# Attention exponentials transposed in 32x32 blocks, product with v on 32x32 array tiles

### What does this kernel compute?

```python
# x: (8, 256, 256); 8 heads of 128 from 2 latent kv groups of 32
x = x + attn(layernorm(x))        # causal: softmax(q k^T * scale) v, then wo
x = x + xattn(layernorm(x), ctx)  # 16 heads, 77 keys, then relu MLP 256-512-256
x = x + ffn(x)                    # bitlinear 256-1024, exact gelu, bitlinear 1024-256
# attn: scores = q k^T * scale, causal; probs = softmax(scores); y = probs v; y @ wo
# bitlinear(x, w, b): xn = rmsnorm(x); s = 127 / max|xn| per row
#   xq = round(xn * s) / s ; wq = ternary(w) ; xq @ wq + b
```

### What does the change do?

`sa_tr` and `sa_copy` go. A and B exponentials of one r lie in one tile `a_s` (384 columns for each c), and `sa_T`, four times an element, transposes it on VectorE, SBUF to SBUF, within blocks of 32x32. `so_pv` contracts 32 keys at a time: 104 matmuls of an element on 32x32 tiles of the array, with 128 or 64 moving columns, into `quad`, which it now shares in turn with the scores. v has to lie on each group of 32 partitions: `sp_v4` stores it to DRAM and loads it four times. `so_y` is one operation for both halves. `f2_hq` of elements 0 to 6 moves from VectorE to ScalarE. The queues of all engines are reordered.

```diff
-        a_sA = sb("a_sA", [P, 4, KC, P])
-        a_sB = sb("a_sB", [P, 4, KC, T])
-        a_p = sb("a_p", [P, KC, 4, 3, P])
+        a_v4 = [sb(f"a_v4{n}", [P, TT * Q4, 2 * L]) for n in range(2)]
+        a_s = sb("a_s", [P, 4, KC, P + T])
+        a_t = sb("a_t", [P, 4, KC, P + T])
...
 QUAD_EMPTIED = {
     ("sa", "suA"): ("dve", ("mkA",)),
     ("sa", "suB"): ("act", ("exB01", "exB11", "exB21", "exB31")),
+    ("so", "pv"): ("dve", ("y",)),
...
+            def sp_v4(i):            # queue of SP
+                sp.wait_ge(*sp_.after("act", "v", i))
+                sp.dma_start(vrows[i].rearrange("(t p) l -> p t l", p=P), a_v[i % 2][:, :, :]).then_inc(st_v, 16)
+                sp.wait_ge(st_v, 16 * (i + 1))
+                sp.wait_ge(*so.after("pe", "pv", i - 2))
+                for a in range(4):
+                    sp.dma_start(a_v4[i % 2][a * L:(a + 1) * L, :, :].rearrange("p (t b) l -> p t b l", t=TT),
+                                 vrows[i].rearrange("(t b p) l -> p t b l", t=TT, b=Q4)).then_inc(ld_v4[i % 2], 16)
...
             def sa_exp(i, u, r):     # ScalarE
-                act.wait_ge(*sa.after("pe", f"tr{u}{r // 2 if u == 'A' else r}", i - 1))
+                act.wait_ge(*sa.after("dve", f"T{r}", i - 1))
-                    nc.scalar.activation(s[:, r, c, :], scores, ACT.Exp, bias=nm[:, r, c:c + 1],
+                    nc.scalar.activation(a_s[:, r, c, keys], scores, ACT.Exp, bias=nm[:, r, c:c + 1],
...
-            def sa_copy(i, u, n):    # ScalarE
-                act.wait_ge(*sa.after("pe", f"tr{u}{n}", i))
-                for c in range(KC):
-                    act.wait_ge(*so.after("pe", f"pv{c}", i - 1))
-                dst, src = transposed_scores(i, u, n)
-                nc.scalar.activation(dst, src, ACT.Copy).then_inc(sa.sem["act"], 1)
...
+            def f2_hq(i, t):         # ScalarE, elements 0 to 6
+                act.wait_ge(*f2.after("act", f"ssq{t}", i))
+                act.wait_ge(*f2.after("pool", f"hqs{t}", i))
+                act.wait_ge(*f2.after("pe", f"hT{t}", i - 1))
+                nc.scalar.activation(f_hq[:, t, :], f_h[:, t, :], ACT.Copy, bias=ROUND16, scale=f_s[:, 15, t:t + 1]).then_inc(f2.sem["act"], 1)
...
+            def sa_T(i, r):          # VectorE
+                for u in ("A", "B"):
+                    dve.wait_ge(*sa.after("act", f"ex{u}{r}1", i))
+                dve.wait_ge(*so.after("pe", "pv", i - 1))
+                nc.vector.transpose(a_t[:, r, :, :].rearrange("p c k -> p (c k)"), a_s[:, r, :, :].rearrange("p c k -> p (c k)")).then_inc(sa.sem["dve"], 1)
...
-                nc.vector.tensor_tensor(a_y[:, c, :], bank("so", f"pv{c}", i)[:, 0:T], a_rd[:, c, :], op=ALU.mult).then_inc(so.sem["dve"], 1)
+                nc.vector.tensor_tensor(by_quadrant(a_y), quad[:, :, 0:T // Q4 * KC].rearrange("p a (n k) -> p a n k", k=L), by_quadrant(a_rd),
+                                        op=ALU.mult).then_inc(so.sem["dve"], 1)
...
-            def sa_tr(i, u, n):      # TensorE
-                for b in range(4):
-                    last = nc.tensor.transpose(dst[:, b * P:(b + 1) * P], src[b], ident[:, :])
...
-            def so_pv(i, c):
-                for t in range(TT):
-                    for r in range(4):
-                        last = mm(dst[r * L:(r + 1) * L, t * P:T], v[:, t, group(r) * L:(group(r) + 1) * L], a_p[:, c, r, 2 * t:2 + t, :],
-                                  start=t == 0, stop=t == TT - 1)
+            def so_pv(i):            # TensorE
+                if quads.emptied("so", "pv", i):
+                    pe.wait_ge(*quads.emptied("so", "pv", i))
+                pe.wait_ge(ld_v4[i % 2], 64 * (i // 2 + 1))
+                for r in range(4):
+                    pe.wait_ge(*sa.after("dve", f"T{r}", i))
+                for b in range(2 * Q4):
+                    kt, kq = divmod(b, Q4)
+                    for a in range(kq if kt else 0, Q4):
+                        for r in range(4):
+                            rows, cols = slice(a * L, (a + 1) * L), slice(r * L, (r + 1) * L)
+                            v = a_v4[i % 2][rows, b, group(r) * L:(group(r) + 1) * L]
+                            p = a_t[rows, r, :, :].rearrange("p c (t k) -> p c t k", t=3)
+                            y = quad[cols, a, 0:KC * TT * L].rearrange("p (c t k) -> p c t k", c=KC, t=TT)
+                            if kt == 0 and b <= a:
+                                last = mm(y, v, p[:, :, 0:TT, b * L:(b + 1) * L], start=b == 0, stop=False)
+                            else:
+                                last = mm(y[:, :, 1, :], v, p[:, :, 1 + kt, kq * L:(kq + 1) * L], start=False, stop=kt == 1 and kq == a)
```

More of the change, by code:

```diff
@@ L37 @@
[L37 to L41, removed]
@@ L442, in decoder_kernel @@
         ld_sh = sem("ld_sh")
+        ld_v4 = [sem(f"ld_v4{n}") for n in range(2)]
+        st_v = sem("st_v")
         ld_q = [sem(f"ld_q{c}") for c in range(KC)]
@@ L747, in _ @@
-            xp_b2(0)
-            pro_t1()
-            xs_split(1, 0)
-            sp_norm(5)
-            sp_rstd(6)
-            xs_split(1, 1)
             xp_rstd(2)
             xp_norm(2)
+            xs_split(1, 0)
+            xs_split(1, 1)
+            sp_rstd(6)
+            sp_norm(6)
+            f1_quant(0, 0)
+            xs_split(2, 0)
+            f1_scale(0, 0)
+            pro_t1()
+            sp_rstd(7)
+            f1_quant(0, 1)
             xp_b2(1)
-            f1_quant(0, 1)
@@ L799, in _ @@
+            f1_quant(2, 1)
+            f2_scale(1, 1)
+            xs_split(4, 0)
+            xs_split(4, 1)
+            xp_b2(4)
             xp_rstd(5)
             xp_norm(5)
+            f1_scale(2, 1)
+            f1_b2(2)
+            f2_rms(2, 0)
             f1_quant(3, 0)
+            f2_quant(2, 0)
+            xs_split(5, 0)
+            xs_split(5, 1)
+            f1_scale(3, 0)
+            f2_rms(2, 1)
+            xp_b2(5)
             f1_quant(3, 1)
-            xs_split(5, 0)
@@ L1131, in _ @@
+            xs_exp(0, 1, 3)
             xs_exp(0, 1, 0)
             xs_exp(0, 1, 2)
+            sa_exp(3, "A", 1)
+            xp_q(1)
             sa_exp(3, "A", 2)
-            xs_exp(0, 1, 1)
-            xs_exp(0, 1, 3)
-            xp_q(1)
-            sp_k(4)
+            f2_pre(1)
             xm_relu(0, 0)
+            xs_mT(1, 0)
+            sa_exp(3, "A", 3)
+            xp_xT(2)
+            sp_xT(5)
+            xp_q(2)
+            sa_exp(3, "B", 0)
+            sa_exp(3, "B", 2)
@@ L1171, in _ @@
-            sa_copy(3, "A", 0)
-            sp_q(5)
+            sp_xT(6)
+            sp_k(5)
+            xs_exp(1, 1, 3)
+            xs_exp(1, 1, 0)
+            xs_exp(1, 1, 1)
+            xs_exp(1, 1, 2)
+            f1_gelu(0, 0)
+            f2_ssq(0, 0)
+            so_rd(3)
+            sa_exp(4, "A", 2)
+            f1_qT(0, 1)
+            sp_q(6)
+            sa_exp(4, "B", 2)
+            sa_exp(4, "B", 0)
+            sa_exp(4, "B", 3)
+            sa_exp(4, "B", 1)
+            sp_k(6)
@@ L1219, in _ @@
+            f2_hT(0, 0)
+            f1_qT(1, 1)
+            sp_v(5)
+            sa_exp(5, "B", 3)
+            sp_q(7)
+            sa_exp(5, "B", 0)
+            sa_exp(5, "B", 2)
+            sa_exp(5, "B", 1)
+            sa_exp(5, "A", 3)
+            xp_xT(3)
             sa_exp(5, "A", 0)
-            sa_copy(5, "B", 1)
             sa_exp(5, "A", 1)
             sa_exp(5, "A", 2)
-            sa_exp(5, "A", 3)
+            f1_qT(1, 0)
+            xp_q(3)
             f1_gelu(1, 1)
+            f2_ssq(1, 1)
@@ L1236, in _ @@
-            sp_xT(7)
-            sa_copy(5, "B", 2)
+            sp_v(6)
+            f1_qT(2, 0)
+            f2_hq(1, 1)
             xs_mT(3, 1)
-            sa_copy(5, "B", 0)
-            sp_v(5)
+            f2_hq(1, 0)
             sp_k(7)
-            so_rd(5)
-            f2_ssq(1, 0)
-            sa_copy(5, "B", 3)
-            sa_copy(5, "A", 0)
+            f1_pre(0)
+            f2_hT(1, 1)
+            f1_gelu(2, 0)
+            f2_pre(3)
             xs_mT(4, 0)
+            xs_exp(3, 1, 0)
@@ L1287, in _ @@
-            sa_copy(6, "B", 1)
-            sa_copy(6, "B", 0)
-            sa_copy(6, "A", 0)
-            so_rd(6)
-            f1_pre(2)
+            xm_relu(3, 1)
+            sp_v(7)
+            f1_qT(3, 0)
+            f1_pre(2)
+            xm_relu(4, 0)
+            f1_pre(3)
+            f2_hq(2, 0)
+            so_rd(6)
+            f1_gelu(2, 1)
+            f1_pre(4)
             xs_mT(5, 0)
+            f2_ssq(2, 1)
             f2_pre(4)
-            f2_ssq(2, 1)
-            f2_ssq(2, 0)
+            sa_exp(7, "A", 1)
@@ L1336, in _ @@
+            xs_mT(6, 0)
+            f1_qT(4, 0)
+            xm_relu(5, 0)
+            f2_pre(5)
+            xs_exp(6, 0, 0)
+            xs_exp(6, 0, 1)
+            xs_exp(6, 0, 3)
+            xs_exp(6, 0, 2)
+            xs_mT(6, 1)
+            f1_qT(4, 1)
+            so_rd(7)
             f2_ssq(3, 0)
```

(374 more changed lines are left out.)

1325 lines of the change are left out of this document (478 added, 847 removed).

### Where does the old version spend its time?

The page is one execution under the profiler, slowest core; times in us unless marked ns, Lnnn a source line. Parts: engine busy times, 40 slices in busy tenths (PEclk is TensorE's granted clock), DMA queues, the critical chain, the costliest instruction groups (busy, mean ns, idle before and its releaser), DMA issues.

```text
span 299.8 us, 9750 instructions
## 1 busy us (share of the span) xinstructions
PE 283.1 (94%) x3458; PEld 228.7 (76%) x3470; DVE 224.0 (75%) x423; ACT 237.7 (79%) x641; POOL 173.0 (58%) x368
## 2 busy tenths in 40 slices
PE   7897999999999999999999999999999999999664
PEld 6465777787888887779798888788878877788443
DVE  1149758585765655999948888898687979999994
ACT  0669988977289578999998769997888798698682
POOL 8234058154746691387745584526538878767861
PEclk9999999999999999999999999999999999999999
DMA  7999100000000000000000000000000000010012
GB/s 212 343 366 357 57 1 3 2 0 2 3 3 3 2 2 2 1 2 2 1 21 20 3 2 20 2 4 2 17 3 3 8 12 2 2 38 20 20 52 70
DMA packets 12103, 12.67 MB, mean 42 GB/s; under 512 B 1685, under 2 KB 11289, under 8 KB 12057
## 3 DMA queue, kind: packets, MB, share of 16 engines
q1 hardware_dynamic: 10648, 11.40, 11.6%
q10 hardware_dynamic: 1408, 0.67, 0.8%
HBM read 9.96 MB, written 2.10 MB: 40 GB/s over the span
## 4 chain that ended last, share of the span: by engine, by line
PE 71%; POOL 9%; DVE 7%; issue 6%; DMA 3%; ACT 2%; SPq 1%; DVEq 0%; POOLq 0%; ACTq 0%
PE bank L1947 8%; PE bank L2141 8%; PE bank L2150 7%; PE bank L2029 7%; PE quad L2114 5%; PE bank L2132 5%; PE quad L2008 4%; PE bank L1953 4%; PE quad L2091 3%; PE bank L2041 3%; PE bank L2170 3%; DMA xres<-in_x 3%; PE bank L2189 2%; PE bank L1941 2%; PE bank L1980 2%
## 5 line engine op out<-in xcount | busy, mean ns | idle before, releaser
L964 ACT ACTIVATE c_p<-quad 77x512 f32<-77x512 f32 x64 | 33.8, 596 | 7.3 <-PE quad L2118 7.3
L927 ACT ACTIVATE a_p<-bank 128x512 f32<-128x512 f32 x48 | 27.2, 608 | 7.7 <-PE bank L2029 7.4
L918 ACT ACTIVATE a_sB<-quad,a_nmB 128x256 f32<-128x256 f32 x64 | 29.8, 491 | 4.2 <-DVE a_nmB L1454 4.1
L2141 PE MATMUL bank<-c_y,xw_s 128*128 128x128 f32 x256 | 32.0, 278 | 0.4 <-DVE c_y L1520 0.4
L2141 PEld LDWEIGHTS bank<-c_y,xw_s 128*128 128x128 f32 x256 | 30.1, 192 | 1.4 <-issue 1.0
L2150 PE MATMUL bank<-xw_s,c_h 128*128 128x256 f32 x128 | 30.8, 383 | 0.0
L1501 DVE TENSOR_REDUCE c_nm<-quad 128x16 f32<-128x1232 f32 x16 | 23.0, 1436 | 7.6 <-PE quad L2091 7.3
L2150 PEld LDWEIGHTS bank<-xw_s,c_h 128*128 128x128 f32 x128 | 23.2, 190 | 3.1 <-ACT c_h L973 0.2
L1604 DVE SCALAR_TENSOR_TENSOR f_h<-bank,f_s,fb_s 128x512 f32<-128x512 f32 x28 | 20.4, 743 | 6.9 <-PE bank L2170 4.1
L918 ACT ACTIVATE a_sA<-a_mA,a_nmA 128x128 f32<-128x128 f32 x64 | 25.2, 411 | 0.0
L973 ACT ACTIVATE c_h<-bank,xb_s 128x128 f32<-128x128 f32 x64 | 18.3, 374 | 7.1 <-PE bank L2141 7.1
(11 more groups left out here) (167 smaller groups left out, 778.1 us busy)
## 6 DMA issues: line engine op xcount, KB each, us to landing
out<-f_o SPq DMA_DIRECT2D x16, 128.0 KB, 1.7
xres<-in_x SPq DMA_DIRECT2D x1, 1536.0 KB, 10.0
c_p<-in_wqT SPq DMA_DIRECT2D x2, 512.0 KB, 7.0
c_p<-in_wo SPq DMA_DIRECT2D x1, 1024.0 KB, 9.7
f_h<-in_fw1T SPq DMA_DIRECT2D x1, 1024.0 KB, 12.2
fw_t<-in_fw2T SPq DMA_DIRECT2D x1, 1024.0 KB, 11.2
xw_s<-in_xw SPq DMA_DIRECT2D x2, 512.0 KB, 9.4
fb_s<-in_fb SPq DMA_DIRECT2D x1, 512.0 KB, 6.4
```

The costliest lines, as they stand in the source:

```text
L918: nc.scalar.activation(s[:, r, c, :], scores, ACT.Exp, bias=nm[:, r, c:c + 1], accum_out=a_sum[:, qt, c, r:r + 1]).then_inc(sa.sem["act"], 1)
L927: nc.scalar.activation(dst, src, ACT.Copy).then_inc(sa.sem["act"], 1)
L964: nc.scalar.activation(c_p[0:M, :, qt * P:(qt + 1) * P].rearrange("p (c j g) t -> p c j g t", c=KC, g=Q2)[:, :, j, :, :], quad[0:M, j, :]. ...
L2141: last = mm(bank("xm", f"w1{t}", i)[:, m * P:(m + 1) * P], xw1_s[:, c, m * P:(m + 1) * P], c_y[:, t, c, :], start=c == 0, stop=c == KC - 1)
```

### How long did it take before?

| | |
|---|---|
| median of three runs | 301.73 us |
| profiled execution, its span | 299.8 us |
| PE busy, instructions | 283.1 us (94%), 3458 |
| PE weight loads | 228.7 us (76%), 3470 |
| DVE busy | 224.0 us (75%), 423 |
| ACT busy | 237.7 us (79%), 641 |
| POOL busy | 173.0 us (58%), 368 |
| chain that ended last | PE 71%, POOL 9%, DVE 7%, issue 6%, DMA 3%, ACT 2% |
| granted TensorE clock | 1.00 in every stretch asked for |
| `so_pv`, L2041: 256 moving columns x128, 128 moving columns x128 | 10.1 us and 6.5 us busy |
| `f2_ssq`, L1010: ScalarE pass over 128x1024 f32 x16 | 1055 ns of one |

### What did the forecast say?

TensorE was taken to bound the kernel, as far as VectorE keeps up: 301.7 us, minus 19 us of TensorE load (45 removed, 26 added), plus 4.5 us given back to waits, about 287 us, 8 in 10 between 278 and 297.

### Did it help?

The edit cost 6.8% of the run time.

The changed kernel is slower: 322.01 us (four runs, 320.4 to 323.38) against 301.52 us before, a ratio of 1.068 (95% interval 1.064 to 1.072). The forecast was 287 us, between 278 and 297.

What follows compares the result with a forecast made beforehand.

Steps and rivals of the forecast that it cites:

- TensorE bounds the kernel, VectorE nearly full: From 120 to 180 us TensorE is busy 59.89 of 60 us; VectorE has 246 us of work in some 265.
- The give-back of 4 to 5 us: Part of TensorE's 19 us gain lost to waits for VectorE and waits from sharing quad between scores and product.
- ScalarE gets lighter, to 225 us: ScalarE loses 27.2 us of copies and gets 14 passes of about 1.06 us, 15 us.
- Removed from TensorE: 45 us: Transposes, 18.5 + 9.8 = 28.3 us, and the old product with v, 10.1 + 6.5 = 16.6 us, go.
- Added to TensorE: 26 us (21 to 29): New product with v: 832 small matmuls, priced from rows at 35 and 25 ns each.
- the 35 ns that were read from the kernel before: Price per small matmul, from a row of 17.8 us for 512 that also use part of the array.
- So TensorE loses 19 us: TensorE's load falls by about 19 us, from 283 to about 264, after removals and the new product.
- v over DRAM comes ahead of its use: Sending v over DRAM costs a few us of latency, but before the product needs it.
- The way to slower: the small matmuls don't overlap, 308 us: Small matmuls cost 55 ns or more, 46 us in all; VectorE's extra 22 us adds waits. Any slowdown over 0.3%: 0.12.

### Why was the prediction wrong?

The forecast was 287 us (278 to 297) with a chance of 0.84 of faster; measured were 322.0 us against 301.5, 6.8% slower.

**The main cause of the loss** is a mechanism that the prediction didn't have. The new product with v is a burst of 416 TensorE instructions an element (104 float32 matmuls, two passes through the array each, with as many weight loads) in 2.70 us, and the instructions don't come in that fast. At six of the eight products TensorE stands still for 1.1 to 1.7 us ("holes", put down to no engine and no transfer) from about when a 16 KB block of instructions lands, 8.2 us in all; and the clock falls to one half behind four of these holes, for 17.1 us, which costs 8.5 us more. Together 16.7 of the 20.5 us by which the kernel got slower. Four runs carry the holes. With the same product in bfloat16, half the instructions, the holes and the mid-kernel falls went and the kernel took 294.6 us, 2.2% under the kernel before (some 15 of the 27 us between it and the changed kernel are saved passes, not holes or clock). With each bfloat16 matmul issued twice, the number of instructions back at 416, the holes were back (12.0 us) and the time was 325.4 us (320.6 to 325.6). A burst of 416 small instructions an element put into the old kernel, and nothing else, took it from 301.1 to 350.4 us, with 13.0 us of such holes. And with dense matmuls added within each float32 product, the holes (all but 0.4 us) and the mid-kernel falls went; these matmuls cost 18.5 us, the time rose by 3.5 only. That the falls of the clock come from the holes is less sure: in these four runs they came and went together, but each time TensorE's work beside the holes changed as well.

This mechanism alone doesn't explain the whole miss. Without holes and mid-kernel falls the changed kernel would, by these sums, have taken some 305 to 307 us (322.0 - 16.7, and 325.5 - 18.5 of the run with dense matmuls), still above 301.5 and far from 287. The rest is in the points below: the gain of TensorE was overstated, and waits for ScalarE and further falls of the clock outweighed what was left of it.

The Trainium skill, "Runtime: NRT & Kernel Launch", section "Instruction fetch mechanics", says that instructions are refilled in blocks of 16 KiB, 256 instructions, and that the cost of crossing a boundary is mostly hidden. On the block the trace agrees (packets of 16,384 bytes). On the hiding it doesn't where 416 instructions are asked for in 2.70 us: the measured holes decide.

Point by point:

- *TensorE bounds the kernel, VectorE nearly full.* TensorE was the bound, as said. VectorE had 239 us of work (246 forecast; a transpose of 768 columns took 956 ns and not 1.06 us) in a longer span, 75% busy. The give-back of 4 to 5 us was argued from waits for VectorE and pointed at the wrong engine: TensorE's waits for VectorE went from 6.7 to 2.7 us, those for ScalarE from 3.2 to 12.2.
- *ScalarE gets lighter, to 225 us.* It had 234.4 us. The rounding passes took 1.15 us each as about forecast (1.06); not counted were table loads, the reload of ScalarE's function table: 17 of 1.28 us in the changed kernel, 12 in the kernel before.
- *Removed from TensorE: 45 us.* Too large. The sum took busy times of groups that overlap their neighbours. Counted from each matmul's end back to the end of the one before, with idle time left out, the transposes took 15.3 + 7.7 us and the old product 11.4 us, 34.4 in all.
- *Added to TensorE: 26 us (21 to 29).* The passes took 22.7 us, counted the same way, inside the range, but by luck, as two errors met: the 35 ns that were read from the kernel before are per pass, and there are 1664 passes, not 832, which would have given 58 us; and a pass on 32x32 tiles takes 22.7 us / 1664 = 13.6 ns, not 35. Holes within the products added 7.1 us.
- *So TensorE loses 19 us.* This is the step that failed. It gains 34.4 - 22.7 = 11.7 us, and gives back 8.2 in holes and 13.7 in clock: the load was summed, and how fast instructions must come, and what the new product does to the clock, were put at nothing.
- *v over DRAM comes ahead of its use.* Held: the trace has no wait of TensorE for it.
- *The way to slower: the small matmuls don't overlap, 308 us.* They overlapped well, at 2.70 us for 104 of them. The way to slower that was named is not the one that came.

Over the spans of the profiled executions, 318.6 - 299.8 = 18.8 us: -11.7 for the passes, +8.2 holes, +13.7 clock, which leaves 8.6 us. Of that 6.3 us is other idle time of TensorE, most of it in the first 60 us and in small waits in the middle; the last 2.3 us are not placed. 3.4 of the 13.7 us of clock fell in the first 16 us, when loads bound the kernel, and may have cost less than it counts. The order of the queues, the turns on `quad` and the move of the rounding to ScalarE were not tried alone, so which of them brings the waits for ScalarE stays open; at the end one wait of 4.4 us for ScalarE stands in the changed kernel and in the bfloat16 one alike. With all but 16 of the 104 matmuls of each product left out (0.5 us an element is left of it) the kernel took 295.5 us, so even a free product would not have brought 287.

### What carries over to other kernels?

Price a split into small tiles by its instructions too: count passes and weight loads, and compare both their number in one burst and their rate with the densest stretch that a trace already shows without holes. If they are far higher, look for holes put down to issue and for instruction packets landing as they begin. Sum up an engine's load by end-to-end times, not by busy times of groups that overlap. Check whether a price that is read from a row is for a matmul or for a pass. And where a cause is found, subtract it: if the kernel is still slower without it, there is a second one.

### What did the runs show of the hardware?

- Instruction supply to TensorE: bursts of 208 instructions in 1.04 us ran through at all eight products; bursts of 416 in 2.12 or 2.70 us met a hole within or just behind them at six of eight products. So the rate alone doesn't make a hole: the 208 came at 200 a microsecond, the 416 of the float32 product at 154. In the changed kernel the six fetches of 16 KB beside the holes took 0.96 to 1.19 us, and work went on 1.35 to 1.47 us after they had landed.
- In the middle of these kernels the clock fell to one half only behind products beside which TensorE had stood still for 1 us or more, for instructions or for another engine; all eight products between dense matmuls, and all eight of half the instructions, kept it at full in the middle of the kernel. Not every hole was followed by a fall (elements 2 and 3 of the changed kernel had holes of 1.35 and 1.16 us without one), and standing still alone didn't do it: in the kernel before TensorE waits for 1.39 and 1.38 us at 283 and 288 us, and the granted clock stays at 1.00 from there to 299 us.
- 32x32 tiles overlap far more than row tiles: 13.6 ns a pass in float32 with 64 and 128 moving columns, against 33 ns for the 32x77 tiles of the cross-attention. The Trainium skill, "TensorE: Matmul & The Clock Gate", section "Measured speedup vs the span model", gives about 4 ns for each further tile of a pack; here a pass costs over three times that, with a weight load for every one.
- A matmul on the whole array between tiled ones costs more than its own time: 12 passes of 120 ns, measured elsewhere in the kernel, lengthened a product by 2.31 us and not 1.44.
